# Each pair of hidden tiles is convolved right after its own matmuls, in the last stage of an eight-core kernel

### What is the reference?

```python
def bit_linear(x, w):
    xq = x + jax.lax.stop_gradient(act_quant(x) - x)
    wq = w + jax.lax.stop_gradient(weight_quant(w) - w)
    return jnp.einsum('bsd,hd->bsh', xq, wq)
...
h = bit_linear(x, w1)
h = depthwise_conv1d(h.transpose(0, 2, 1), conv_w, conv_b)   # 3 taps
h = h.transpose(0, 2, 1)
h = jax.nn.silu(h)
return bit_linear(h, w2)
```

### Which lines change?

The 8 groups no longer come after the 16 tiles of a half: the code of a group becomes a function, called after every second tile. The arithmetic and the buffers are the same. VectorE and GpSimd now wait for the copies (p4he) at every group instead of at the first of a half. The rest of the diff adds a log of emitted operations, which is switched off (PROF_LOG = False).

```diff
     def p4_back(t):
         b = t % 2
         k.wait("tensor", "p4oe", k.val("p4oe"))
+
+        def conv_group(hh, qq):
+            q0 = qq * 2
...
+            for eng in ("vector", "gpsimd"):
+                k.wait(eng, "p4he", k.val("p4he"))
+                if hh == 0 and qq == 0:
+                    k.wait(eng, "p4oe", k.val("p4oe"))
+                k.wait(eng, "p4cq", k.val("p4cq"))
+            v1 = k.tt("vector", tA3, h3[:, :, 0:OW], cw3(0), ALU.mult, inc="p4cv")
+            v2 = k.tt("gpsimd", tB3, h3[:, :, 2:2 + OW], cw3(1), ALU.mult, inc="p4cv")
+            k.wait("vector", "p4cv", v2)
+            v3 = k.tt("vector", tA3, tA3, tB3, ALU.add, inc="p4cv")
+            k.wait("gpsimd", "p4cv", v3)
+            v4 = k.tt("gpsimd", tB3, h3[:, :, 4:4 + OW], cw3(2), ALU.mult, inc="p4cv")
+            k.wait("vector", "p4cv", v4)
+            v5 = k.tt("vector", tA3, tA3, tB3, ALU.add, inc="p4cv")
+            k.wait("gpsimd", "p4cv", v5)
+            v6 = k.tt("gpsimd", tA3, tA3, cb3, ALU.add, inc="p4cv")
+            k.wait("scalar", "p4cv", v6)
+            k.wait("scalar", "p4hqw", k.val("p4hqw"))
+            k.act(cbuf[:, (hh * 16 + q0) * OW:(hh * 16 + q0 + 2) * OW], tA[:], AF.Silu,
+                  inc="p4cq")
+
         for hh in range(2):
             for hc16 in range(16):
                 hc = hh * 16 + hc16
...
                 k.cp("scalar", hbuf[:, hc16 * TW:(hc16 + 1) * TW], pm[:], inc="p4he")
-            vhe = k.val("p4he")
+                if hc16 % 2 == 1:
+                    conv_group(hh, hc16 // 2)
...
-            for qq in range(8):
-                q0 = qq * 2
...
-                for eng in ("vector", "gpsimd"):
-                    if qq == 0:
-                        k.wait(eng, "p4he", vhe)
-                        k.wait(eng, "p4oe", k.val("p4oe"))
-                    k.wait(eng, "p4cq", k.val("p4cq"))
...
```

More of the change, by code:

```diff
@@ L53, in __init__ @@
         self.ops = {e: [] for e in self.ENGINES}
+        self.log = {}
         self.sems = {}
@@ L100, in _post @@
         self.ops[eng].append(lambda e, fn=fn, h=h, k=inck: fn(e).then_inc(h, k))
+        if PROF_LOG:
+            import sys as _s
+            self.log.setdefault(eng, []).append(
+                f"op@{_s._getframe(2).f_lineno} inc={inc}")
         return s[1]
@@ L108, in wait @@
         self.ops[eng].append(lambda e, h=h, v=v: e.wait_ge(h, v))
+        if PROF_LOG:
+            import sys as _s
+            self.log.setdefault(eng, []).append(
+                f"wait {sem}>={v} @{_s._getframe(1).f_lineno}")
     def dma(self, q, out, in_, inc, **kw):
@@ L1479, in p4_back @@
         k.wait("tensor", "p4oe", k.val("p4oe"))
+        def conv_group(hh, qq):
+            q0 = qq * 2
+            h3 = hbuf[:].rearrange("p (c w) -> p c w", c=16)[:, q0:q0 + 2, :]
+            cwr = cw[:].rearrange("p (c t) -> p c t", c=32)
+            cw3 = lambda tap: cwr[:, hh * 16 + q0:hh * 16 + q0 + 2, tap:tap + 1] \
+                .broadcast_to([128, 2, OW])
+            cb3 = cb4[:, hh * 16 + q0:hh * 16 + q0 + 2].unsqueeze(2) \
+                .broadcast_to([128, 2, OW])
+            tA3 = tA[:].rearrange("p (c w) -> p c w", c=2)
+            tB3 = tB[:, 0:QW4].rearrange("p (c w) -> p c w", c=2)
+            for eng in ("vector", "gpsimd"):
[17 more added lines that the diff above has]
+                  inc="p4cq")
         for hh in range(2):
@@ L1493, in p4_back @@
                 k.cp("scalar", hbuf[:, hc16 * TW:(hc16 + 1) * TW], pm[:], inc="p4he")
-            vhe = k.val("p4he")
+                if hc16 % 2 == 1:
+                    conv_group(hh, hc16 // 2)
             if t == 0 and hh == 0 and "h" in P4DBG:
-                k.wait("sync", "p4he", vhe)
+                k.wait("sync", "p4he", k.val("p4he"))
                 k.dma("sync", io["dbg_h"], hbuf[:], "p4dbgc")
@@ L1835, in build_fused @@
         k = K(nc, stack)
+        k.log = {}
+        global LAST_K
+        LAST_K = k
         alloc_common(k, io, stream=False)
@@ L1881 @@
 WQ_IN_P3 = False
+PROF_LOG = False
+LAST_K = None
 def kernel_fused(**inputs):
```

### What did one profiled run look like?

How to read it: one execution, slowest core, us unless ns; L and a number is a source line. 1 busy time by engine, 2 the same in 40 slices (tenths; PEclk the granted TensorE clock), 3 DMA queues, 4 the chain that set the end, 5 groups by cost and what they waited for, 6 DMA issues and landing times.

```text
span 6421.1 us, 39888 instructions; the slowest of 8 cores (6385.6 to 6421.1 us)
## 1 busy us (share of the span) xinstructions
PE 2254.6 (35%) x11808; PEld 1181.3 (18%) x11808; DVE 1842.4 (29%) x3018; ACT 1018.3 (16%) x2047; POOL 1486.9 (23%) x1304
## 2 busy tenths in 40 slices
PE   1345423644535633555720000232323231313323
PEld 0111111211212211222410000221212121212222
DVE  0023432332333333221243322222222223232222
ACT  0000032322322223212030000111111111101011
POOL 0000030110101124333332121233232323233332
PEclk8565556766767765777855555555666665656666
DMA  8840023011020010000124423100000000000000
GB/s 145 108 56 0 1 78 92 1 46 59 1 83 16 1 53 14 14 14 14 27 95 160 165 87 130 59 0 14 7 7 14 0 14 0 14 0 14 1 7 7
DMA packets 129587, 258.89 MB, mean 40 GB/s; under 512 B 16705, under 2 KB 79298, under 8 KB 124482
## 3 DMA queue, kind: packets, MB, share of 16 engines
q1 hardware_dynamic: 78786, 202.23, 9.6%
q0 software_dynamic: 50592, 54.11, 6.3%
HBM read 268.22 MB, written 42.21 MB: 48 GB/s over the span
## 4 chain that ended last, share of the span: by engine, by line
PE 32%; DVE 19%; DMA 16%; POOL 16%; issue 8%; ACT 6%; DVEq 1%; SPq 0%; ACTq 0%; POOLq 0%; another core or an unknown queue 0%
PE p4pm L120 8%; PE psm L120 7%; PE p3psv L120 6%; POOL p4tB L136 5%; POOL p4tA L136 4%; DMA xkv<-xT 4%; DMA wqsw2T<-w2T 3%; DVE p4tA L136 3%; POOL XB L136 3%; DVE Y L136 2%; DVE X L136 2%; DMA wqsw1T<-w1T 2%; DMA qbuf<-qTw 2%; PE p4pt L123 1%; DVE p4c L144 1%
## 5 line engine op out<-in xcount | busy, mean ns | idle before, releaser
L136 POOL TENSOR_TENSOR p4tB<-p4h,cw 128x512 f32<-128x512 bf16 x256 | 331.5, 1295 | 604.6 <-ACT p4h L127 371.0
L136 POOL TENSOR_TENSOR Y<-Y,p2asb 128x416 f32<-128x416 f32 x120 | 144.4, 1236 | 1214.8 <-ACT p2bsb L127 1214.8
L120 PE MATMUL p4pm<-p4xq,w1q 128*128 128x260 bf16 x2048 | 262.9, 295 | 431.4 <-ACT p4h L127 415.0
L120 PE MATMUL p4pm<-p4c,w2q 128*128 128x256 bf16 x2048 | 242.2, 284 | 347.7 <-DVE p4c L144 347.7
L120 PE MATMUL p3psv<-XB,w3w 128*128 128x416 bf16 x1280 | 274.1, 383 | 191.5 <-POOL XB L136 190.9
L120 PEld LDWEIGHTS p4pm<-p4xq,w1q 128*128 128x128 bf16 x2048 | 212.8, 105 | 481.5 <-issue 435.9
L120 PEld LDWEIGHTS p4pm<-p4c,w2q 128*128 128x128 bf16 x2048 | 208.0, 102 | 385.4 <-issue 353.2
L136 DVE TENSOR_TENSOR p4tA<-p4tA,p4tB 128x512 f32<-128x512 f32 x256 | 177.2, 692 | 293.6 <-POOL p4tB L136 293.6
L136 POOL TENSOR_TENSOR p4tA<-p4c,p4tB 128x512 f32<-128x512 bf16 x128 | 148.1, 1157 | 402.4 <-ACT p4tB L127 223.7
L123 PE MATMUL p4pt<-idenb,p4c 128*128 128x128 bf16 x512 | 64.7, 305 | 501.2 <-ACT p4c L132 418.5
L136 POOL TENSOR_TENSOR XB<-X,a3sb 128x416 bf16<-128x416 f32 x160 | 164.8, 1063 | 304.2 <-ACT a3sb L127 304.2
(11 more groups left out here) (251 smaller groups left out, 4342.7 us busy)
## 6 DMA issues: line engine op xcount, KB each, us to landing
xkv<-xT POOLq DMA_DIRECT2D x32, 1024.0 KB, 16.1
wqsw1T<-w1T SPq DMA_DIRECT2D x16, 2048.0 KB, 8.9
wqsw2T<-w2T SPq DMA_DIRECT2D x64, 512.0 KB, 3.7
qbuf<-qTw SPq DMA_DIRECT2D x96, 256.0 KB, 3.7
sbuf<-sTe SPq DMA_DIRECT2D x96, 256.0 KB, 4.2
xspill<-X SPq DMA_DIRECT2D x2, 8320.0 KB, 25.9
X<-xin SPq DMA_DIRECT2D x1, 8320.0 KB, 48.3
xrb<-xspill SPq DMA_DIRECT2D x5, 1664.0 KB, 10.5
```

The lines of the kernel that those rows point to most:

```text
L120: e.matmul(o, l, r, start=s, stop=p), inc, 1)
L136: e.tensor_tensor(o, a, b, p), inc, 1)
```

### How fast was the old version?

| what | value |
|---|---|
| time, two runs | 6424.91 and 6494.62 us, median 6459.76 us |
| profiled execution, own time | 6422.67 us |
| profiled execution, span of the slowest core | 6421.1 us |
| spans of the 8 cores | 6385.6 to 6421.1 us |
| busy: PE, DVE, ACT, POOL | 2254.6, 1842.4, 1018.3, 1486.9 us |
| chain that ended last, by engine | PE 32%, DVE 19%, DMA 16%, POOL 16%, issue 8%, ACT 6% |
| first matmuls (p4pm<-p4xq,w1q) x2048 | 262.9 us busy, 431.4 us idle before them, 415.0 of it until ACT p4h |
| Silu (p4c<-p4tA) x128 | 80.5 us busy, 697.2 us idle before, 697.1 of it until POOL p4tA |

### What was predicted before the run?

A serial chain, no full engine, bounds the changed stretch. Per column tile 15.8 + 16.1 = 31.9 us become 4.3 + 15 x 0.65 = 14.0; 143 us over 8 tiles, from 6424.91 to 6282, stated as 6290 us, range 6250 to 6345.

### Faster or slower?

The edit saved 2.5% of the run time.

| | before | after |
|---|---|---|
| median of the runs | 6448.22 us (6419.03 to 6506.99, 10 runs) | 6278.3 us (6262.62 to 6323.38, 11 runs) |
| ratio after / before | | 0.9747, 95% interval 0.9707 to 0.9788 |
| profiled execution, own time | 6422.67 us | 6305.79 us |
| its span, slowest core | 6421.1 us | 6304.2 us |

The kernel became 2.5% faster.

The account below looks back on a forecast made before the run.

Parts of the forecast that it names:

- The wait between the halves: Per column tile, between its halves: VectorE idle 17.89 us against 2.06 us between groups, so the second half's matmuls cost 15.8 us.
- The start of the tile: Per column tile: the first half's matmuls, last copy and handover, about 16.1 us, shrink to the first pair's 4.3 us.
- The copies between Silu and next group: Two copies stay exposed after the Silu, about 0.65 us with a second wait, 15 times per column tile.
- The 8 us added for small handovers: Whole kernel: 6282 us was raised to 6290 us, as small handovers may cost a little more.
- The way to the other side: Each of 128 groups waits 0.3 us longer, giving back 38 us: about 6320 us; within 2% had chance 0.38.

### Why was the prediction right?

**The main cause: the first matmul's time went behind a chain that does not need TensorE.** Before, a column tile's two halves each stopped the chain of convolution groups for 16 tiles of matmuls. After, only the first pair of tiles is waited for. Two runs show it: with half of these matmuls left out the old order became 80 us faster (6342.99 against 6422.74 us), while the new order kept its ratio to the kernel before, 0.9747, with the same half left out (its traces show 12 us less, 0.2%, all at the first pair of each column tile, and no change between groups). From a tile's first copy to its last Silu the time fell from 134.1 to 114.7 us, 155 us over 8 tiles, and between these stretches nothing changed.

**The size: 143 us forecast, 155 us found.** The forecast of 6290 us lies 12 us above the measured median of 6278.3 us, and 2.2% in the sum stand against 2.5% (interval 2.1 to 2.9%). Term by term, for one column tile:

- The wait between the halves, forecast as 15.8 us: before, VectorE waited there for 18.2 us on average over the 8 tiles, 16.1 us more than the 2.06 us between groups; after, it waits there no longer than at any other group. With the second half alone interleaved the tile got 10.8 us shorter, where 16.1 less 8 times the 0.61 us of the last term below are 11.2.
- The start of the tile, forecast as 16.1 us shrinking to 4.3, a gain of 11.8: from the first copy to the first Silu it fell from 21.55 to 9.04 us on average, a gain of 12.5. From first matmul to first group it was 16.6 us before and 4.1 us after. The forecast had read one of the quicker tiles for the first, and a second half's first matmuls after a long idle of TensorE for the other (3.7 us for two tiles).
- The copies between Silu and next group, forecast as 0.65 us: measured 0.61 us, the growth of VectorE's wait from 2.06 to 2.67 us. That these are the copies and nothing else was shown by issuing them one pair earlier: the wait went back to 2.06 us and the kernel to 6188.6 us.

Together 16.1 + 12.5 - 15 x 0.61 = 19.4 us a tile, as measured, where 17.9 were forecast: every term was a little too pessimistic.

That 6290 us itself lies so near the median is partly luck. The forecast subtracted from 6424.91 us, one of the quicker runs of the kernel before, whose ten-run median is 6448.22 us; 0.9747 of 6424.91 is 6262 us. The 8 us added for small handovers were not needed, and the median after includes runs up to 6323.38 us.

**Why the copies come after the Silu although their matmuls are long done.** In the new trace TensorE had both banks full at 5012.30 us and ScalarE took them at 5015.46, 3.2 us later: ScalarE stands at the Silu of the current group, which waits for GpSimd, and the copies are behind it in the program. The Trainium skill, "TensorE: Matmul & The Clock Gate", section "Architectural detail: the array is 16× 32×32, not 1× 128×128", says that ScalarE's queue is strictly first in, first out. The trace agrees: all 120 pairs of copies behind a Silu on the slowest core start 0.53 to 0.54 us after the start of the Silu, and with the order in the program changed they no longer stood between that Silu and the next group.

**The way to the other side that the forecast named,** 0.3 us more at every group from a ScalarE that wakes later, did not come: the groups' own operations kept their lengths, and the interval between groups grew by about 0.61 us, which was less than the 0.65 us that the forecast had set aside.

**A slower TensorE did not matter.** The matmuls that were moved took 404 ns each after against 295 before, at a lower granted clock (numbers below). In the group read above they end 3.2 us before they are needed, so the clock is not on the path there; the same change of order with half the matmuls shows the same time between groups, 7.04 us.

### What carries over to other kernels?

When two stages take turns and use different engines, find the chain that runs in the longer one and ask what of the other stage it really needs: here two tiles of sixteen. After interleaving, an engine that serves both stages in program order (here ScalarE, for copies and Silus) decides what stays exposed; price that by its own instructions between the two ends of the chain, and try to issue them one step earlier. Halving the hidden work is a quick proof that it is hidden: the time must not move by more than the part that is still exposed, here 12 us of 6260.

### What did the runs show of the hardware?

The granted clock of the first matmuls fell when they were spread out. Busy time of each engine in one column tile's stretch of the kernel after, core 3 (columns in the first line):

```profile
core 3: us, PE busy (x) PEld busy (x) DVE busy (x) ACT busy (x) POOL busy (x), PEclk, DMA share, GB/s
5234.20:5349.20 115.00, 53.67 (x248) 33.66 (x246) 33.22 (x48) 19.66 (x49) 57.87 (x48) 0.59 0.00 0
```

TensorE works about 3.4 us of every 7 and is granted 0.59 over the stretch, near the lower of its two levels, 1.2 of 2.4 GHz; the same tile's stretch on core 7, on the other die, gives 0.59 too. Before, with the 16 tiles in one piece, the same reading gave 0.94 over 15.8 us of a first half's matmuls and 0.86 over 15 us of a second half's, after 52 us of idling. Over a whole tile's stretch it was 0.63 before, so what changed is the clock at which these matmuls ran.

VectorE and GpSimd lengthen each other, and which of them pays goes by who starts first. In the first column tile of the kernel after:

```profile
4133.80 1.04 POOL L145 TENSOR_TENSOR p4tB<-p4h,cw 128x512 f32<-128x512 bf16 x1 [2.75 <-ACT p4h L136]
4134.12 1.27 DVE L145 TENSOR_TENSOR p4tA<-p4h,cw 128x512 f32<-128x512 bf16 x1 [4.25 <-ACT p4h L136]
```

Here GpSimd began 0.32 us earlier, took its usual 1.04 us, and VectorE took 1.27 instead of 0.69 us. In a later group of this core, at 5009 us, VectorE began 0.03 us earlier and kept its 0.69 us, and GpSimd took 1.56 us. GpSimd began first in 3 of the 128 groups of this core, and in all three VectorE took 1.25 to 1.27 us; in the other 125 VectorE kept its 0.69 us. The Trainium skill, "SBUF — State Buffer", section "Who interferes with whom", says that a VectorE instruction with two SBUF inputs contends with a GpSimd instruction that reads SBUF, that the order of issue decides who is held up, and that TensorE and ScalarE wait for nobody. The trace agrees on who pays. With TensorE and ScalarE beside them in the run with the copies one pair ahead, the two operations kept 0.69 and 1.55 us.
